# Convolving the first 8 heads ahead of the fourth tile's linear, in 64-column halves, with logits by token groups and the last head in two parts

### What does this kernel compute?

```
# layer 1: linear with a routed low-rank part (E=8 experts of rank 16, top 2 by logits + language bias)
logits = x @ Wr.T + bias;  gates = softmax over the two largest, 0 elsewhere
x = x + x @ W.T + 2 * ((x @ A) * gates) @ B
# layer 2: causal convolution along the 512 values, one kernel K[h] for each head
K[h, l] = 2 Re sum_n Ct[h, n] exp(dtA[h, n] * l)
y = causal_conv(x, K) + x * D[h]
x = x + where(l < length[b], y, 0)
```

### What was edited?

The logits of a tile are taken per group of 128 tokens into one 32-partition group of PSUM each, summed over the four blocks of values in PSUM, so that one transpose a tile is left where there were four, and VectorE's sums over the four parts go; all four tiles share the banks cv0 and cv1, and ScalarE copies the last three tiles' logits at once. `convolve(0)`, the first 8 heads, stands ahead of `linear(3)` and `kernels(1)` in TensorE's program, with their `selected(0)` behind `factors(1)` in VectorE's and their stores ahead of the second batch's kernels in SyncE's. Each convolution matmul becomes two, with 64 columns of weights and the same moving columns, which write PSUM partitions 0 to 63 and 64 to 127. The last head is done in two parts, output blocks 2 and 3 and then 0 and 1, each with its own bank, select and store.

```diff
--- before.py
+++ after.py
@@ -26,6 +26,7 @@
 FAR = -3.0e38
 WARM = 15
 SLOTS = 8
+HALF = P // 2
 SPREAD = 16
 FALL = P // SPREAD
 COLS = 4
@@ -79,7 +80,7 @@
         len_i, len_f = sb("len_i", [P, B], I32), sb("len_f", [P, B])
         pos, mask = sb("pos", [P, KB, B]), sb("mask", [P, KB, B], I32)
         bias = sb("bias", [P, E])
-        part = sb("part", [P, TILES, TOK])
+        part = sb("part", [P, TILES, P])
         NJ = (TILES - 1) * SUB
         lg, lg2, eq, sel1, sel2 = (sb(n, [P, NJ, E]) for n in ("lg", "lg2", "eq", "sel1", "sel2"))
         m1, m2, rm, dm, e2, den, g1, g2 = (sb(n, [P, NJ]) for n in ("m1", "m2", "rm", "dm", "e2", "den", "g1", "g2"))
@@ -136,15 +137,13 @@
 
             return x[:, t].rearrange("p k n -> p (k n)").rearrange("p (h k b) -> p h k b", h=ROWS, k=KB)
 
-        UNITS = [(2 * q, 2, (cv0, cv1)[q % 2]) for q in range(H // 2 - 1)] + [(H - 2, 1, cv1), (H - 1, 1, ps_r)]
+        UNITS = [(2 * q, 2, (cv0, cv1)[q % 2], 0, KB) for q in range(H // 2 - 1)]
+        UNITS += [(H - 2, 1, cv1, 0, KB), (H - 1, 1, ps_r, KB // 2, KB), (H - 1, 1, bank[0], 0, KB // 2)]
         PER_TILE = ROWS // 2
 
         def units_of(t):
 
-            return range(PER_TILE * t, PER_TILE * (t + 1) + (t == TILES - 1))
-
-        R_BANK = [ps_r, cv0, cv1, ps_r]
-        RT_BANK = [cv0, cv0, cv1, ps_r]
+            return range(PER_TILE * t, PER_TILE * (t + 1) + 2 * (t == TILES - 1))
 
         block = ctx.enter_context(nc.Block())
 
@@ -194,19 +193,23 @@
 
             def store(n):
 
-                h0, nh, _ = UNITS[n]
+                h0, nh, _, o0, o1 = UNITS[n]
                 sp.wait_ge(s_sel, n + 1)
-                o = x1(h0 // ROWS)[:, h0 % ROWS:h0 % ROWS + nh].rearrange("p h k b -> p (h k b)")
-                c0 = (h0 % 2) * KB * B
-                sp.dma_start(y[h0 // 2][:, c0:c0 + nh * KB * B], o).then_inc(s_y, 16)
+                o = x1(h0 // ROWS)[:, h0 % ROWS:h0 % ROWS + nh, o0:o1].rearrange("p h k b -> p h (k b)")
+                c0, c1 = (h0 % 2) * KB * B + o0 * B, ((h0 % 2) + nh - 1) * KB * B + o1 * B
+                sp.dma_start(y[h0 // 2][:, c0:c1], o).then_inc(s_y, 16)
 
             store_kernels(0)
             copy_kernels(0)
             for q in range(SLOTS):
                 load_toeplitz(q)
+            for n in units_of(0):
+                store(n)
             store_kernels(1)
             copy_kernels(1)
-            for n in range(len(UNITS)):
+            for n in units_of(0):
+                load_toeplitz(SLOTS + n)
+            for n in range(PER_TILE, len(UNITS)):
                 store(n)
                 if n < H // 2 - SLOTS:
                     load_toeplitz(SLOTS + n)
@@ -309,10 +312,12 @@
                 for k in range(KB):
                     high_part(t, k)
 
-            def parts_of_logits(t):
-
-                act.wait_ge(s_logit, t + 1)
-                S.activation(part[:, t], R_BANK[t][:], ACT.Copy).then_inc(s_part, 1)
+            def logits_out(first, last):
+
+                act.wait_ge(s_logit, last + 1)
+                tiles = slice(first, last + 1)
+                S.activation(part[:, tiles], cv0[:].rearrange("p (t n) -> p t n", n=P)[:, tiles], ACT.Copy)\
+                 .then_inc(s_part, 1)
 
             def softmax_exp(n, nj):
 
@@ -370,16 +375,14 @@
                 S.activation(w_hi[:, k], w_f[:, k], ACT.Copy).then_inc(s_w_hi, 1)
             act.wait_ge(s_a, 16)
             S.activation(a_hi[:], a_f[:], ACT.Copy).then_inc(s_a_hi, 1)
-            parts_of_logits(0)
+            logits_out(0, 0)
             act.wait_ge(s_b, 16)
             S.activation(b_hi[:], b_f[:], ACT.Copy).then_inc(s_b_hi, 1)
             softmax_exp(0, SUB)
             high_parts(1)
             gate(0)
             gated_high(0)
-            parts_of_logits(1)
-            parts_of_logits(2)
-            parts_of_logits(3)
+            logits_out(1, 3)
             first_layer(0)
             high_parts(2)
             softmax_exp(1, NJ)
@@ -451,13 +454,11 @@
             def route(n, tiles):
 
                 nj = SUB * len(tiles)
-                for i, t in enumerate(tiles):
-                    dve.wait_ge(s_lgt, t + 1)
-                    parts = RT_BANK[t][:].rearrange("p (j k e) -> p j e k", j=SUB, e=GROUP)[:, :, 0:E]
-                    V.tensor_reduce(lg[:, SUB * i:SUB * (i + 1)], parts, AX, ALU.add).then_inc(s_lg, 1)
-                dve.wait_ge(s_lg, tiles[-1] + 1)
+                dve.wait_ge(s_lgt, tiles[-1] + 1)
+                across = cv1[:].rearrange("p (j e) -> p j e", e=GROUP)[:, SUB * tiles[0]:SUB * (tiles[-1] + 1), 0:E]
                 l_, l2, a_, b_ = lg[:, 0:nj], lg2[:, 0:nj], sel1[:, 0:nj], sel2[:, 0:nj]
-                step(V.tensor_tensor(l_, l_, bias[:, None, :].to_broadcast([P, nj, E]), ALU.add))
+                V.tensor_tensor(l_, across, bias[:, None, :].to_broadcast([P, nj, E]), ALU.add).then_inc(s_lg, 1)
+                dve.wait_ge(s_lg, n + 1)
                 best(l_, m1, sel1, nj)
                 step(V.scalar_tensor_tensor(l2, a_, FAR, l_, ALU.mult, ALU.add))
                 best(l2, m2, sel2, nj)
@@ -533,12 +534,12 @@
             def selected(t):
 
                 for n in units_of(t):
-                    h0, nh, ps = UNITS[n]
+                    h0, nh, ps, o0, o1 = UNITS[n]
                     dve.wait_ge(s_conv, n + 1)
-                    m_ = mask[:].rearrange("p k b -> p (k b)")[:, None].to_broadcast([P, nh, KB * B])
-                    o = x1(t)[:, h0 % ROWS:h0 % ROWS + nh].rearrange("p h k b -> p h (k b)")
-                    V.copy_predicated(o, m_, ps[:, 0:nh * KB * B].rearrange("p (h f) -> p h f", h=nh))\
-                     .then_inc(s_sel, 1)
+                    m_ = mask[:, o0:o1].rearrange("p k b -> p (k b)")[:, None].to_broadcast([P, nh, (o1 - o0) * B])
+                    o = x1(t)[:, h0 % ROWS:h0 % ROWS + nh, o0:o1].rearrange("p h k b -> p h (k b)")
+                    c = ps[:].rearrange("p (h f) -> p h f", h=2)[:, 0:nh, o0 * B:o1 * B]
+                    V.copy_predicated(o, m_, c).then_inc(s_sel, 1)
 
             dve.wait_ge(s_x0[0], 16)
             V.tensor_copy(x_hi[:, 0, 0], x[:, 0, 0]).then_inc(s_x_hi, 1)
@@ -626,8 +627,8 @@
             gated(3)
             gated_low(3)
             factors(1)
+            selected(0)
             kernels(1, ps_h)
-            selected(0)
             selected(1)
             selected(2)
             selected(3)
@@ -640,22 +641,17 @@
 
                 if t == 0:
                     pe.wait_ge(s_wr, 16)
-                if t == 1:
-                    pe.wait_ge(s_lg, 1)
-                if t == 3:
-                    pe.wait_ge(s_gt_s, 1)
                 for k in range(KB):
                     pe.wait_ge(*((s_x[t], 16) if t else (s_x0[k], 16)))
-                    last = T.matmul(R_BANK[t][GROUP * k:GROUP * (k + 1), :], wr_s[:, k], x[:, t, k],
-                                    start=True, stop=True)
+                    for j in range(SUB):
+                        last = T.matmul(cv0[GROUP * j:GROUP * (j + 1), P * t:P * (t + 1)], wr_s[:, k],
+                                        x[:, t, k, P * j:P * (j + 1)], start=(k == 0), stop=(k == KB - 1))
                 last.then_inc(s_logit, 1)
 
             def logits_across(t):
 
-                pe.wait_ge(s_part, t + 1)
-                for j in range(SUB):
-                    last = T.transpose(RT_BANK[t][:, P * j:P * (j + 1)], part[:, t, P * j:P * (j + 1)], ident[:])
-                last.then_inc(s_lgt, 1)
+                pe.wait_ge(s_part, min(t, 1) + 1)
+                T.transpose(cv1[:, P * t:P * (t + 1)], part[:, t], ident[:]).then_inc(s_lgt, 1)
 
             def low_rank_in(t):
 
@@ -677,7 +673,7 @@
 
                 if t:
                     pe.wait_ge(s_wide, t)
-                    pe.wait_ge(s_lg, TILES)
+                    pe.wait_ge(s_lg, 2)
                     pe.wait_ge(s_gt_s, t)
                 else:
                     pe.wait_ge(s_gates, 1)
@@ -749,9 +745,12 @@
                     acc = ps[:].rearrange("p (h o b) -> p h o b", h=2, o=KB)
                     for i in range(nh):
                         h = h0 + i
-                        for d in range(KB):
-                            last = T.matmul(acc[:, i, d:KB], g[:, q % SLOTS, h % 2, P * d:P * (d + 1)],
-                                            x1(t)[:, h % ROWS, 0:KB - d], start=(d == 0), stop=(d == KB - 1))
+                        for d in range(o1):
+                            lo = max(o0, d)
+                            for c0 in (0, HALF):
+                                last = T.matmul(acc[c0:c0 + HALF, i, lo:o1],
+                                                g[:, q % SLOTS, h % 2, P * d + c0:P * d + c0 + HALF],
+                                                x1(t)[:, h % ROWS, lo - d:o1 - d], start=(d == 0), stop=(d == o1 - 1))
                     last.then_inc(s_conv, 1)
 
             pe.wait_ge(s_ident, 1)
@@ -785,10 +784,10 @@
             low_rank_out(2)
```

(2 more changed lines are left out.)

### Where does the old version spend its time?

The page is one execution under the profiler, slowest core; times in us unless marked ns, Lnnn a source line. Parts: engine busy times, 40 slices in busy tenths (PEclk is TensorE's granted clock), DMA queues, the critical chain, the costliest instruction groups (busy, mean ns, idle before and its releaser), DMA issues.

```text
span 123.4 us, 1879 instructions
## 1 busy us (share of the span) xinstructions
PE 118.7 (96%) x702; PEld 100.6 (82%) x702; DVE 67.3 (55%) x171; ACT 38.9 (32%) x64; POOL 15.8 (13%) x55
## 2 busy tenths in 40 slices
PE   4999999999999989999999999999999999999991
PEld 4987588468888868887878888789999999999991
DVE  0096747998988799677799606002242234224331
ACT  4144704654904329971053591070000000000000
POOL 4143000300888800000000000000000000000000
PEclk9999999999999999999999999999999999999999
DMA  3899995000000000000060899992629999994233
GB/s 83 209 365 243 419 433 222 4 0 3 0 0 0 0 5 0 3 0 0 8 221 0 236 274 272 276 272 47 213 92 280 311 371 370 381 394 188 85 123 135
DMA packets 10552, 20.15 MB, mean 163 GB/s; under 512 B 2160, under 2 KB 2832, under 8 KB 10128
## 3 DMA queue, kind: packets, MB, share of 16 engines
q1 hardware_dynamic: 10400, 19.98, 50.0%
q10 hardware_dynamic: 144, 0.07, 0.2%
HBM read 15.76 MB, written 5.59 MB: 173 GB/s over the span
## 4 chain that ended last, share of the span: by engine, by line
PE 94%; DVE 2%; issue 1%; POOL 1%; ACT 0%; POOLq 0%; DVEq 0%
PE cv L753 30%; PE bank L706 8%; PE bank L708 8%; PE bank L709 8%; PE cv L759 4%; PE bank L720 3%; PE bank L693 3%; PE ps_h L667 3%; PE bank L722 3%; PE bank L721 3%; PE bank L696 3%; PE ps_h L670 3%; PE ps_h L673 3%; PE bank L699 3%; PE ps_r L649 2%; PE cv L649 2%
## 5 line engine op out<-in xcount | busy, mean ns | idle before, releaser
L753 PE MATMUL cv<-x,g 128*128 128x256 f32 (+1 forms) x248 | 37.4, 314 | 0.0
L753 PEld LDWEIGHTS cv<-x,g 128*128 128x128 f32 x248 | 35.9, 191 | 1.7
L540 DVE COPY_PREDICATED x<-mask,cv 128x512 f32<-128x512 int32 (+1 forms) x16 | 11.5, 716 | 28.9 <-PE cv L753 28.9
L706 PE MATMUL bank<-x_hi,w_hi 128*128 128x512 f32 x48 | 19.0, 395 | 0.0
L709 PE MATMUL bank<-x_lo,w_hi 128*128 128x512 f32 x48 | 18.7, 390 | 0.0
L708 PE MATMUL bank<-x_hi,w_lo 128*128 128x512 f32 x48 | 18.7, 389 | 0.0
L347 ACT ACTIVATE x<-bank 128x512 f32<-128x512 f32 x16 | 9.6, 599 | 16.5 <-PE bank L722 15.3
L434 DVE TENSOR_TENSOR x_lo<-x,x_hi 128x512 fp32r<-128x512 f32 x16 | 10.4, 686 | 1.5 <-ACT x_hi L302 1.4
L709 PEld LDWEIGHTS bank<-x_lo,w_hi 128*128 128x128 f32 x48 | 9.0, 188 | 1.9
L706 PEld LDWEIGHTS bank<-x_hi,w_hi 128*128 128x128 f32 x48 | 9.0, 188 | 1.8
L708 PEld LDWEIGHTS bank<-x_hi,w_lo 128*128 128x128 f32 x48 | 9.0, 188 | 1.8
(11 more groups left out here) (171 smaller groups left out, 138.2 us busy)
## 6 DMA issues: line engine op xcount, KB each, us to landing
g<-shifts SPq DMA_DIRECT2D x32, 256.0 KB, 5.7
y<-x SPq DMA_DIRECT2D x15, 256.0 KB, 4.8
x<-xt SPq DMA_DIRECT2D x3, 1024.0 KB, 9.0
shifts<-kpad SPq DMA_DIRECT2D x2, 640.0 KB, 4.1
w_f<-wt SPq DMA_DIRECT2D x4, 256.0 KB, 5.7
x<-xt SPq DMA_DIRECT2D x4, 256.0 KB, 6.0
a_f<-at SPq DMA_DIRECT2D x1, 256.0 KB, 7.1
b_f<-bt SPq DMA_DIRECT2D x1, 256.0 KB, 4.9
```

Source lines behind the costliest of these rows:

```text
L540: V.copy_predicated(o, m_, ps[:, 0:nh * KB * B].rearrange("p (h f) -> p h f", h=nh))\
L706: T.matmul(bank[o][:], w_hi[:, k, P * o:P * (o + 1)], x_hi[:, t % 2, k], start=(k == 0), stop=False)
L753: last = T.matmul(acc[:, i, d:KB], g[:, q % SLOTS, h % 2, P * d:P * (d + 1)], x1(t)[:, h % ROWS, 0:KB - d], start=(d == 0), stop=(d == KB ...
```

### What were the times without the change?

| | |
|---|---|
| median of 3 runs | 126.39 us (126.33 to 127.0) |
| the profiled execution's own time | 126.03 us |
| its span in the trace | 123.4 us |
| TensorE busy (PE) | 118.7 us, 96% |
| TensorE weight loads (PEld), overlapping PE | 100.6 us, 82% |
| VectorE busy (DVE) | 67.3 us, 55% |
| ScalarE busy (ACT) | 38.9 us, 32% |
| granted TensorE clock | full in all 40 slices |
| chain that ended last, by engine | PE 94%, DVE 2%, issue 1%, POOL 1% |

### What did the forecast say?

The prediction took TensorE's matmuls in program order as the bound. It summed 126.4 - 1.0 - 0.4 + 4.5 = 129.5 us, leaned to 128.8 us, with 8 times in 10 between 125.4 and 131.5.

### Did it help?

Change in run time: +1.4%.

The changed kernel takes 128.24 us (median; 127.39 to 128.8), the kernel before, run beside it, 126.36 us (126.06 to 127.0). The ratio is 1.0144, 95% interval 1.0105 to 1.0182: 1.4% slower.

What follows compares the result with a forecast made beforehand.

Steps and rivals of the forecast that it cites:

- a leaning to the halves: Final adjustment of the forecast: leaning a little to a gain by the halved convolution matmuls, from 129.5 to 128.8 us.
- TensorE in program order bounds the kernel.: Whole kernel: the chain of waits is almost wholly TensorE's matmuls in program order; the 32 heads' convolution is its last 38.5 us.
- The first unit waits 3.2 us for g.: At the moved convolve(0): the first unit needs two loads of g, the second landing near 71.3; TensorE idles 3.2 us.
- Unit 2 starts 9.3 us after `low_rank_in(3)` ends (77.4 less 68.1), held by a select behind `factors(1)`.: Moved heads: unit 2 needs unit 0's bank, whose 0.7 us select follows factors(1), ending at 76.6; 1.3 us more waiting.
- Halving the weight columns brings nothing.: Convolution matmuls: halves run side by side without cutting streaming; counted as nothing, between 4 us saved and 3 us lost.
- The waits cost 4.5 us.: Moved first heads: the waits for g and the first select together cost 4.5 us, which nothing gives back.
- Twelve transposes less and other logit matmuls save 1.0 us.: Logits on TensorE: twelve transposes at 0.11 us save 1.3 us; some 0.3 us goes into the shorter logit matmuls.
- A smaller last select and store save 0.4 us.: Kernel's end: the last select covers half as much and the last store is smaller, saving about 0.4 us.
- The second batch of g just meets `convolve(2)`.: Later convolution heads: the second batch of g, due near 105.5 us, just meets convolve(2).

### Why the kernel got slower, and what the prediction had right and wrong

Some names first: g are the weights of the convolution, which come by DMA; a unit is two heads convolved into one PSUM bank, and the select is VectorE's copy out of that bank, behind which the bank is free for the next unit but one; `factors(1)` is VectorE's work on the factors of the second batch of convolution kernels; `low_rank_in(3)` is the stage ahead of the place to which the first 8 heads (units 0 to 3) were moved.

The main cause of the measured slowdown is that the first 8 heads were put where TensorE had to wait for them. With that move alone taken back the kernel took 121.79 us against 128.24: the move costs 6.45 us, and everything else in the change gains 4.4 us on the 126.19 us of before. With two of the four blocks of the last tile's linear put ahead of these heads, 5.4 us of work, no unit waited any more and the kernel took 122.66 us: 5.6 us of the loss were gone.

By the traces (spans 125.0 us in the changed kernel, and 119.2 with the move taken back) the difference of 5.8 us divides so:

- 9.26 us pass from the end of `low_rank_in(3)` to the start of unit 2, for two units that need 4.37 (two at 2.18, the spacing of the selects): 4.9 us.
- Units 2 and 3 take 4.58 us and not 4.37: 0.2 us. The linear stage behind them takes 14.45 us and not 14.23: 0.2 us.
- The last 24 heads take 26.84 us where 24 heads at 1.096 take 26.3: 0.5 us. The first unit that needs g's second batch is 0.3 us longer than the others; the loads of that batch are now issued from 99.5 us on, and from 90.9 in the kernel before. The trace names no wait there, so that it is late g is argued, not shown.
- From the last select to the end of the span 2.85 us pass, not 2.5: 0.35 us.
- Less 0.3 us by which this execution's `low_rank_in(3)` ended sooner (67.0, not 67.3 us).

The medians differ by 0.65 us more than the traced spans. The traced execution of the changed kernel is its fastest of four; a longer half clock does not explain the other three, as their mean granted clock was 0.986 or 0.987 and that of the traced one 0.984. The start may: in the six traces of the changed kernel and its variants, whose TensorE program is the same up to there, `low_rank_in(3)` ended between 67.0 and 68.0 us, earliest in this one. That is a likely reason, not a shown one.

The forecast was 128.8 us, slower, with 125.4 to 131.5; the measured 128.24 us lies in it. That it came within 0.6 us is in part luck: the gain of the halves, put at nothing, was 3.4 us, and the waits, put at 4.5 us, cost 6.45 us, so two errors of 3.4 and 2 us stood against each other, with 0.7 us taken off the sum of 129.5 as a leaning to the halves. With the measured terms the sum is 126.2 - 3.4 - 1.0 + 6.45 = 128.25 us. Point by point:

- **"TensorE in program order bounds the kernel."** Right. Every wait that the move made in TensorE's program came out in the time.
- **"The first unit waits 3.2 us for g."** Right: 3.08 us, from the end of `low_rank_in(3)` at 67.0 us to 70.09. The 3.2 us were read off the issue and landing of the same loads in the trace of before, when TensorE did not need them yet.
- **"Unit 2 starts 9.3 us after `low_rank_in(3)` ends (77.4 less 68.1), held by a select behind `factors(1)`."** The moment was right, 9.26 us; the picture of how it is reached was not complete. The forecast had the two units run at full pace and TensorE idle for 1.3 us. In fact the granted clock was 0.50 behind the idle time, the two units took 6.16 us in place of about 4.4, and ended just as the select did. Filling the wait with idle work restored the clock (1.00) and gave 127.89 us, with the wait for the select now visible; putting the selects first gave 128.35 us, with the clock alone holding; both together gave 126.97 us, against 128.24 of the changed kernel. Two holders released the same unit at the same time, so that removing either one brought at most 0.35 us.
- **"Halving the weight columns brings nothing."** This is the step that failed. The halves alone in the kernel before gave 122.80 us against 126.19: 3.4 us saved, 0.105 us for each head (the last stage's 37.25 us for 31 heads became 33.99). The forecast took the time of a matmul to be the streaming of its moving columns, which halves do not shorten, and named 4 us as the outer bound of a gain. The loss that it had counted on outweighed the gain, so the direction held. What the traces show is that the gain sits in the matmuls with 64 moving columns (248 to 221 ns) and in those with 256 that follow them (406 to 381 ns). The weight loads became shorter as well, 191 to 137 ns; that a full-width load was too long to hide behind the shortest matmul fits this, but no run isolated it. The Trainium skill (TensorEngine Tiling (Array Packing), section "Key Properties") says that different tiles can load weights and multiply in parallel; a head that gets faster with twice the instructions agrees with it.
- **"The waits cost 4.5 us."** Too small: the move costs 6.45 us. The same wait is worth more when a unit is shorter. Unit 2 is held to a fixed moment, 9.3 us on, and the two units that fill this time need 4.8 us at the old pace but 4.4 at the new, which makes 4.9 us of waits; the other 1.5 us are the smaller pieces listed above and the 0.65 us that the traces leave open. The forecast had counted no other cost of the move.
- **"Twelve transposes less and other logit matmuls save 1.0 us."** About right: `low_rank_in(3)` ended 1.07 us earlier in the changed kernel, though only 0.1 to 0.95 us earlier in the five variants that have the same logits. By the medians, the kernel with the move taken back is 1.0 us faster than the kernel before with the halves alone (121.79 and 122.80 us), and its convolution starts 0.77 us earlier.
- **"A smaller last select and store save 0.4 us."** Not seen. The last select takes 0.30 us and not 0.44, but from its start to the end of the span 2.85 us pass in the changed kernel, where it was 2.6 before; in the other traces with the same last select it is between 2.5 and 3.05 us. From the start of the convolution to the end of the span the kernel with the move taken back takes 37.7 us, and so does the kernel before with the halves alone, which does its last head in one part. So the last head in two parts brought nothing.
- **"The second batch of g just meets `convolve(2)`."** Right within a little: one unit is 0.3 us longer (2.48 against 2.18).

### What carries over to other kernels?

Before a stage is moved forward on the engine that bounds the kernel, list for its first units what each waits for (a landing, a buffer freed by another engine's program order) and the moment of each in the trace of before. Counted from the end of the stage ahead, those moments hardly moved here (3.08 us against 3.2 read before the change, 9.26 against 9.3), and the work that stands ahead must reach to the last of them: here two of four blocks moved with it gave back 5.6 of 6.45 us. When two holders meet at one moment, a test that removes one says nothing of either; remove both. And time each part of a bundled change by itself, as here a gain of 4.4 us was hidden under a loss of 6.45.

### What did the runs show of the hardware?

- An fp32 convolution head of four 128x128 weight blocks took 1.20 us, and 1.096 us with each block split into two 64-column halves that write PSUM partitions 0 to 63 and 64 to 127, although no column was left empty before.
- After 3.08 us without a matmul TensorE's granted clock was 0.50, and stayed there until between 73 and 74.5 us in one execution, which worked again from 70.09 us on, and to about 76 us in that of another kernel, which worked again from 70.23. With matmuls in most of that gap, and 0.58 us without, it stayed at 1.00.
